# Reordering the two last leading steps and step 0 of a gated delta-rule decoder kernel

## The chip, the cores and the metric

One Trainium2 chip, all 8 of its cores. Each core runs the same program on 2 of the 16 batch elements; nothing is exchanged between cores. The metric is the device time in microseconds of the slowest core. TensorE, VectorE, ScalarE and GpSimd each run their own instruction list in order, and wait for each other by counting semaphores only; SyncE (SP) issues almost all DMAs.

## What is computed

A decoder layer with three blocks, each followed by a residual sum and a layer norm: a recurrent attention, a cross attention with a learned temperature, and a feed-forward block. The change lies in the first of them, whose core is this recurrence over 256 tokens, for 8 heads with a 128 x 128 state S:

```python
q = silu(conv(x @ Wq)); k = silu(conv(x @ Wk)); v = silu(conv(x @ Wv))     # 3 keys and values per token
q, k = l2norm(q) * d ** -0.5, l2norm(k); beta = 2 * sigmoid(x @ Wb); g = -exp(A_log) * softplus(x @ Wa + dt_bias)
def step(S, inp):
    S = S * exp(gt)[..., None, None]
    for i in range(3):
        kS = einsum('bhd,bhde->bhe', ki, S)
        S = S + bi[..., None, None] * (ki[..., None] * (vi - kS)[:, :, None, :])
    return S, einsum('bhd,bhde->bhe', qt, S)
```

## The kernel before

**Tiling.** The recurrence runs in CH = 8 chunks of TOK = 32 tokens, that is L = 96 keys per chunk. Within a chunk the 96 x 96 triangular system (I + N) is inverted: three 32 x 32 diagonal blocks per head by repeated squaring (`powers`, lv 0 to 4), one Newton correction in float32 (`error`, `refine`), and then the blocks off the diagonal (`across`, `next_blocks`, `last_block`). With the inverse R the chunk's update of the state is a handful of products: `keys` (turned keys), `values`, `from_state` (keys and queries times the state), `y` (R times the weighted right-hand side Wn), `outer` (the new state) and `outputs`.

**Software pipeline.** `step(c)` works on four chunks at once: chunk c (the state: `y`, `outer`, `outputs`), n = c + 1 (`back`: the inverse is corrected and put together, `values`, `keys`, `from_state`), m = c + 2 (`front`: the powers) and q = c + 3 (`stage`: norms, `dots`, decay-weighted blocks). Steps c = -3, -2 and -1 lead in, and run beside the last projections; each has an order of its own, written out by hand for each engine (`first_stage`, the branch `c == 1 - SLOTS` with SLOTS = 3, the branch `c == -1`). Steps 0 to 7 share one list with conditions. All of this runs once per batch element, twice per core. Between the elements lies `between(b)`, and at the end `both_tails` does the rest of the layer for both.

**What sets the order.** Every engine runs its list in the order in which the program has it; there is no scheduler. A helper begins with its semaphore waits, so whatever stands behind it on that engine waits too.

The places that the change touches, and the lines under which their instructions stand in the profile:
- GpSimd, `step`: `one_plus` (L480), `rest` (L485), `first_power` (L492), `inverse_cast` (L497), `key_roots` (L502, square roots of the key norms, used by ScalarE's `vn_out`), `diagonal` (L516); the convolution taps of `part` are L438 to L442, `squares` L449, `decays` L463 and L467.
- ScalarE, `step`: `stage_v` (L773, three activations that fill VT, the values of a chunk), `blocks` (L782), `first_turned` (L790), `power` (L801), `y_out` (L806), `vn_out` (L814).
- TensorE, `step`: projections `part` (L1188), `dots` (L1283), `powers` (L1316), `error` (L1326), `refine` (L1335), `last_block` (L1363), `y` (L1373), `outer` (L1382), `values` (L1407), `keys` (L1417), `from_state` (L1425).
- VectorE, `step`: `roots_in` (L1877 to L1884, the norms; L1882 makes bneg), `n_and_weights` (L1895), `turned` (L1903), `wn` (L1911), `power_turned` (L1933), `sums` (L1941), `weighted_keys` (L1949), `error_sum` (L1956), `inverse_turned` (L1983).

Waits that the steps below use: `powers(lv)` for lv > 1 waits for `sums(lv - 1)` and for `power_turned(lv - 1)`; `powers(1)` for `power_turned(0)` and `one_plus`; `powers(0)` for `first_turned` and `first_power`. `power_turned(lv)` waits for ScalarE's `power(lv)`, which waits for `powers(lv)`. `n_and_weights(q, g)` waits for `dots(q, g)` and reads what `roots_in` wrote. `keys(1)` waits for `weighted_keys(0)`, as both halves share bank 1; `keys(0)` of the next step waits for `weighted_keys(1)`. `wn(c, g)` waits for `from_state(g)` and `vn_out(g)`, `y(g)` for `wn(c, g)`. `error` waits for `sums(4)`, `refine` for `error_sum` and `inverse_cast`, `across` for the turned result of `refine`. `outer(g)` waits for `y_out(g)`, `values(0)` for `stage_v`. `first_turned` waits for `turned`.

TensorE's part of step 0 and later, in the order of the program before:

```python
error(); keys(0); y(0); powers(0); refine(); y(1); outer(0); powers(1); across()
dots(q, 0); norms_k(q, 0); norms_k(q, 1); norms_q(q); powers(2); outer(1); values(0)
outputs(); powers(3); next_blocks(); values(1); dots(q, 1); keys(1); last_block()
powers(4); outputs_turned(); from_state(0); from_state(1)
```

## Time and profile before

| | |
|---|---|
| median of 3 runs | 559.95 us (559.69 to 563.26) |
| the profiled execution | 559.25 us |
| its span on the slowest core (core 2) | 557.5 us |
| spans of the eight cores | 547.4 to 557.5 us |
| TensorE busy | 493.5 us (89%), 8402 matmuls |
| VectorE, ScalarE, GpSimd busy | 418.7, 353.3, 264.6 us |
| mean granted TensorE clock on core 2 | 0.954 |

The span runs from the first to the last instruction of the core; the execution's own time has what lies around it, 1.75 us more. Times in timelines count from the start of the span. A timeline row has start, length, engine, line, operation, output and inputs, their sizes, the number of instructions merged, and in brackets the idle time of the engine ahead of the row and what ended it. PEld are TensorE's weight loads, which overlap its matmuls.

The leading steps c = -2 and c = -1 and the start of step 0 lie at about 80 to 114 us in the first batch element and at about 310 to 343 us in the second, on core 2.

### The profile page before, as it was taken

How to read it: one execution, taken by the hardware profiler on the slowest of the kernel's cores; microseconds unless marked ns; L12 is line 12 of the kernel's file. 1: busy time of each engine (PE TensorE's matmuls, PEld its weight loads, DVE VectorE, ACT ScalarE, POOL GpSimd, SP SyncE). 2: the span in 40 equal slices, each digit the busy share in tenths (PEclk: the TensorE clock that was granted, in tenths of full speed). 3: DMA queues.
4: the chain of work that ended last, by engine and by line, in shares of the span. 5: the costliest groups of instructions: out<-in, count | busy, mean ns of one | idle time of the engine just before them, and what ended most of it. 6: DMA issues, size and time to landing. Idle time of an engine off the chain costs nothing.

```text
span 557.5 us, 20038 instructions; the slowest of 8 cores (547.4 to 557.5 us)
## 1 busy us (share of the span) xinstructions
PE 493.5 (89%) x8402; PEld 420.7 (75%) x8402; DVE 418.7 (75%) x1182; ACT 353.3 (63%) x957; POOL 264.6 (47%) x286
## 2 busy tenths in 40 slices
PE   6879988899899999978999888989999997888895
PEld 6758766688888888766878677878888885667774
DVE  0978996678888876086799875878888626798875
ACT  1857775566677664446678654767766547596842
POOL 1416597268666642052169846656775335000030
PEclk7979999699999999989999978989999999889999
DMA  7224295000000020003642000000000600000000
GB/s 213 76 76 151 78 275 159 3 5 3 4 4 4 4 79 9 1 0 88 232 153 76 1 4 4 4 3 4 4 6 3 228 2 2 0 1 0 1 21 19
DMA packets 7337, 27.82 MB, mean 50 GB/s; under 512 B 764, under 2 KB 3024, under 8 KB 4944
## 3 DMA queue, kind: packets, MB, share of 16 engines
q1 hardware_dynamic: 7056, 26.43, 14.6%
q8 instruction: 67, 1.10, 0.8%
q14 instruction: 22, 0.18, 0.1%
q10 hardware_dynamic: 192, 0.12, 0.1%
HBM read 24.99 MB, written 1.55 MB: 48 GB/s over the span
## 4 chain that ended last, share of the span: by engine, by line
PE 55%; DVE 20%; ACT 11%; issue 7%; POOL 4%; DMA 1%; POOLq 0%; SPq 0%; DVEq 0%; ACTq 0%
PE bank L1188 9%; DVE co L1862 6%; PE bank L1373 6%; PE bank L1425 5%; PE bank L1382 5%; PE bank L1283 4%; PE bank L1316 4%; PE bank L1407 3%; PE bank L1417 3%; PE bank L1231 2%; PE bank L1395 2%; PE bank L1326 2%; ACT state_all L722 2%; PE bank L1266 1%; ACT co L709 1%
## 5 line engine op out<-in xcount | busy, mean ns | idle before, releaser
L1188 PE MATMUL bank<-xT,w_part 128*128 128x256 f32 x512 | 123.6, 399 | 9.0 <-DVE co L1862 4.8
L1188 PEld LDWEIGHTS bank<-xT,w_part 128*128 128x128 f32 x512 | 100.1, 200 | 28.5 <-issue 9.5
L1862 DVE SCALAR_TENSOR_TENSOR co<-bank,first_table,co 128x253 f32<-128x253 f32 (+2 forms) x252 | 100.3, 472 | 27.7 <-ACT co L709 27.7
L801 ACT ACTIVATE desk<-bank 96x256 f16<-96x256 f32 x64 | 23.9, 374 | 60.3 <-PE bank L1316 60.3
L709 ACT ACTIVATE co<-bank,first_table 128x256 f32<-128x256 f32 x112 | 46.1, 486 | 24.6 <-PE bank L1188 24.5
L1933 DVE STREAM_TRANSPOSE desk<-desk 96x256 f16<-96x256 f16 x64 | 28.1, 440 | 27.3 <-ACT desk L801 27.1
L438 POOL TENSOR_TENSOR state_all<-state_all 128x512 f32<-128x512 f32 x14 | 17.7, 1267 | 64.2 <-ACT state_all L722 64.2
L516 POOL TENSOR_TENSOR r_and_v<-space,ones 32x256 f32<-32x256 f32 x48 | 34.5, 719 | 15.5 <-PE bank L1373 9.0
L1911 DVE SCALAR_TENSOR_TENSOR state_all<-bank,e_in,r_and_v 128x128 f32<-128x128 f32 x128 | 35.3, 337 | 8.5 <-PE bank L1425 8.3
L1316 PE MATMUL bank<-desk 32*32 32x64 f16 (+1 forms) x1920 | 33.1, 186 | 8.8 <-issue 3.2
L1316 PEld LDWEIGHTS bank<-desk 32*32 32x32 f16 x1920 | 23.7, 93 | 20.6 <-issue 16.8
L1373 PE MATMUL bank<-state_all,r_and_v 128*128 128x128 f32 x256 | 35.2, 282 | 1.9 <-DVE state_all L1911 1.4
L528 POOL TENSOR_TENSOR rstd<-rs_in,minus_half 128x2 f32<-128x2 f32 x16 | 11.2, 701 | 53.6 <-DVE rs_in L1972 53.6
L814 ACT ACTIVATE r_and_v<-bank,vnorm 96x128 f32<-96x128 f32 x128 | 35.0, 344 | 0.9 <-PE bank L1407 0.9
L1373 PEld LDWEIGHTS bank<-state_all,r_and_v 128*128 128x128 f32 x256 | 31.0, 191 | 2.8 <-DVE state_all L1911 1.6
L722 ACT ACTIVATE state_all<-bank,first_table 128x253 f32<-128x253 f32 (+2 forms) x84 | 32.0, 496 | 0.0
L1382 PE MATMUL bank<-state_all 96*128 96x128 f32 x224 | 31.4, 283 | 0.0
L1927 DVE SCALAR_TENSOR_TENSOR state_all<-state_all,e_in,bank 128x128 f32<-128x128 f32 x112 | 30.8, 335 | 0.3 <-PE bank L1382 0.3
L806 ACT ACTIVATE state_all<-bank 128x512 f32<-128x512 f32 x32 | 19.0, 592 | 18.1 <-PE bank L1373 18.1
L449 POOL TENSOR_TENSOR space<-space 128x1024 f32<-128x1024 f32 x12 | 22.7, 1891 | 14.4 <-ACT space L740 14.4
L1949 DVE TENSOR_TENSOR state_all<-bank,kend 96x512 f32<-96x512 f32 x32 | 21.7, 679 | 9.5 <-PE bank L1382 7.9
L1382 PEld LDWEIGHTS bank<-state_all 96*128 96x128 f32 x224 | 27.4, 193 | 0.7
(313 smaller groups left out, 1273.9 us busy)
## 6 DMA issues: line engine op xcount, KB each, us to landing
w_part<-in_w_parts SPq DMA_DIRECT2D x17, 1024.0 KB, 5.9
w_part<-in_w_parts SPq DMA_DIRECT2D x4, 256.0 KB, 7.2
w_o<-in_w_o SPq DMA_DIRECT2D x1, 1024.0 KB, 10.2
xT<-in_xT SPq DMA_DIRECT2D x2, 256.0 KB, 5.0
xwk<-in_xwk SPq DMA_DIRECT2D x1, 512.0 KB, 10.9
xwq<-in_xwq SPq DMA_DIRECT2D x1, 512.0 KB, 12.4
xwo<-in_xwo SPq DMA_DIRECT2D x1, 512.0 KB, 14.3
x_tok<-in_x SPq DMA_DIRECT2D x2, 256.0 KB, 11.1
```

The lines of the kernel that those rows point to most:

```text
L516: pool.tensor_tensor(R[r, :, BLK * k:BLK * k + BLK], rd32[r], ones[r, 0:BLK].unsqueeze(1).to_broadcast([BLK, H, BLK]), ALU.mult).then_inc( ...
L709: ins = A(co[:, i, :], src[:, j, :], ACT.Copy, scale=conv_w[:, i, CONV - 1:CONV])
L722: ins = A(tap[k][:, j, late_by:], src[:, j, 0:T - late_by], ACT.Copy, scale=conv_w[:, i, k:k + 1])
L814: ins = A(Vn[0:L, h, :], bank[6 + g][0:L, P * j:P * j + P], ACT.Copy, scale=vnorm[n % SLOTS][:, h:h + 1])
L1188: ins = MM(bank[proj_bank(b, n, q)][:, T * j:T * j + T], w_bank[e][:, q, k, DH * j:DH * j + DH], xT[:, k, :], start=(k == 0), stop=(k == K ...
L1316: ins = MM(bank[0][r, 2 * BLK * h + lo:2 * BLK * h + hi], Mp[cur][r, h], NR[cur][r, h, lo:hi], start=True, stop=True)
L1373: ins = MM(bank[6 + g][:, P * j:P * j + P], R[:, h, :], Wn[:, h, :], start=True, stop=True)
L1382: ins = MM(bank[6 + g][:, P * j:P * j + P], Ks[:, h, :], Y[0:L, h, :], start=True, stop=True)
L1862: v.scalar_tensor_tensor(o, src[:, j, 0:T - late_by], conv_w[:, tile, k:k + 1], o, ALU.mult, ALU.add).then_inc(s["tap_v"], 1)
L1911: ins = v.scalar_tensor_tensor(Wn[:, h, :], bank[6 + g][:, P * j:P * j + P], e_in[:, 0, c * H + h:c * H + h + 1], Vn[:, h, :], ALU.mult, A ...
L1927: ins = v.scalar_tensor_tensor(S[:, h, :], S[:, h, :], e_in[:, 1, c * H + h:c * H + h + 1], bank[6 + g][:, P * j:P * j + P], ALU.mult, ALU ...
L1933: v.transpose(Mp[(lv + 1) % 2], Np[(lv + 1) % 2]).then_inc(s["nm_v"], 1)
```

## The change

- TensorE: in c = -1, powers(4) goes ahead of from_state(1); in step 0, keys(0) and refine go behind y(1).
- VectorE: in c = -2, power_turned(0) goes ahead of roots_in; in c = -1, weighted_keys(0) goes ahead of n_and_weights(q, 1), and sums(4) and inverse_turned go ahead of wn(0, 1).
- ScalarE: stage_v(1) moves from the end of c = -1 into step 0, between y_out(1) and power(2).
- GpSimd: in c = -1, key_roots goes to just behind diagonal, and one_plus for chunk 2 comes from the start of step 0 to the end of c = -1.

No instruction is added or dropped.

```diff
--- before.py
+++ after.py
@@ -539,12 +539,13 @@
                         return
                     if c == -1:
                         diagonal(n)
+                        key_roots(q)
                         first_power(q)
                         rest(m)
                         inverse_cast(m)
-                        key_roots(q)
+                        one_plus(m + 1)
                         return
-                    if front:
+                    if front and c > 0:
                         one_plus(m)
                     if stage:
                         squares(b, q)
@@ -884,7 +885,6 @@
                         power(3)
                         outer_block(0, 2, 3, "r02_ps", "rf_a")
                         blocks(q)
-                        stage_v(m)
                         first_turned(q)
                         return
                     if last and more:
@@ -903,6 +903,8 @@
                         power(1)
                     if state:
                         y_out(1)
+                    if c == 0:
+                        stage_v(n)
                     if front:
                         power(2)
                     if last and not more:
@@ -1473,23 +1475,26 @@
                         pe.wait_ge(s["wt_p"], b + 1)
                         last_block()
                         keys(1)
+                        powers(4)
                         from_state(1)
-                        powers(4)
                         return
                     if back:
                         error()
                     if c == CH - 2:
                         context_rows()
-                    if back:
+                    if back and c > 0:
                         keys(0)
                     if state:
                         y(0)
                     if front:
                         powers(0)
-                    if back:
+                    if back and c > 0:
                         refine()
                     if state:
                         y(1)
+                    if c == 0:
+                        keys(0)
+                        refine()
                     if last and not more:
                         scores(0, 0)
                     if last:
@@ -1985,8 +1990,8 @@
 
                     if c == 1 - SLOTS:
                         part(b, EARLY - 1, banks=(2,))
+                        power_turned(0)
                         roots_in(q)
-                        power_turned(0)
                         n_and_weights(q, 0)
                         power_turned(1)
                         sums(1)
@@ -2013,14 +2018,14 @@
                         wn(0, 0)
                         power_turned(2)
                         sums(2)
+                        weighted_keys(0)
                         n_and_weights(q, 1)
                         power_turned(3)
                         sums(3)
-                        weighted_keys(0)
+                        sums(4)
+                        inverse_turned()
                         wn(0, 1)
-                        sums(4)
                         turned(q)
-                        inverse_turned()
                         weighted_keys(1)
                         return
                     if c > 0:
```

## Rows read from the trace of the kernel before

**Rows 1.** The page's chain that ended last, shares of the span by engine
```profile
PE 55%; DVE 20%; ACT 11%; issue 7%; POOL 4%; DMA 1%; POOLq 0%; SPq 0%; DVEq 0%; ACTq 0%
```

**Rows 2.** Timeline of TensorE, c = -2 of the second batch
```profile
310.02 1.97 PE L1188 MATMUL bank<-xT,w_part 128*128 128x256 f32 x8 [1.03 <-DVE co L1862]
...
313.42 0.41 PE L1316 MATMUL bank<-desk 32*32 32x64 f16 x24 [1.43 <-DVE desk L1933]
...
315.68 0.41 PE L1316 MATMUL bank<-desk 32*32 32x64 f16 x24
```

**Rows 3.** Timeline of VectorE, same stretch
```profile
310.47 2.25 DVE L1882 SCALAR_TENSOR_TENSOR bneg<-inv,beta_s 96x8 f32<-96x8 f32 x1
...
312.84 0.43 DVE L1933 STREAM_TRANSPOSE desk<-desk 96x256 f16<-96x256 f16 x1
...
313.20 1.08 DVE L1895 SCALAR_TENSOR_TENSOR x_both<-bank,bneg,space 96x128 f32<-96x128 f32 x4
```

**Rows 4.** Timeline of GpSimd, same stretch
```profile
311.43 1.27 POOL L439 TENSOR_TENSOR co<-co,state_all 128x512 f32<-128x512 f32 x1
...
312.94 1.26 POOL L442 TENSOR_TENSOR co<-co,state_all 128x512 f32<-128x512 f32 x1
```

**Rows 5.** Timeline of TensorE, c = -1 and step 0 of the second batch
```profile
332.68 0.69 PE L1363 MATMUL bank<-r_and_v,desk 96*32 96x32 f32 x16
...
334.89 0.98 PE L1417 MATMUL bank<-later_table,space 128*96 128x128 f32 x4 [1.51 <-DVE state_all L1949]
...
335.66 1.91 PE L1425 MATMUL bank<-state_all,space 128*128 128x128 f32 x8
...
339.21 0.70 PE L1326 MATMUL bank<-space,desk 32*32 32x32 f32 x48 [1.31 <-DVE space L1941]
...
343.33 1.06 PE L1382 MATMUL bank<-state_all 96*128 96x128 f32 x8
```

**Rows 6.** Timeline of VectorE, c = -1 of the second batch
```profile
320.90 0.12 DVE L1877 TENSOR_SCALAR epsq<-bank 128x2 f32<-128x2 f32 x1
...
332.45 1.12 DVE L1895 SCALAR_TENSOR_TENSOR w_part<-bank,bneg,space 96x128 f32<-96x128 f32 x4 [0.76 <-PE bank L1283]
...
334.16 0.67 DVE L1949 TENSOR_TENSOR state_all<-bank,kend 96x512 f32<-96x512 f32 x1
...
337.61 1.12 DVE L1911 SCALAR_TENSOR_TENSOR state_all<-bank,e_in,r_and_v 128x128 f32<-128x128 f32 x4 [2.78 <-PE bank L1425]
...
338.98 0.43 DVE L1903 STREAM_TRANSPOSE desk<-desk 96x256 f32<-96x256 f32 x1
```

**Rows 7.** Timeline of ScalarE, c = -1 and step 0 of the second batch
```profile
334.96 1.27 ACT L773 ACTIVATE space<-co 128x256 f32<-128x256 f32 x3
...
339.45 0.42 ACT L790 ACTIVATE desk<-desk 96x256 f16<-96x256 f32 x1 [3.21 <-DVE desk L1903]
...
347.37 0.38 ACT L801 ACTIVATE desk<-bank 96x256 f16<-96x256 f32 x1 [1.73 <-PE bank L1316]
```

**Rows 8.** Timeline of GpSimd, c = -1 of the second batch
```profile
338.08 0.72 POOL L492 TENSOR_TENSOR desk<-desk,ones 96x256 f16<-96x256 f32 x1 [10.42 <-PE bank L1316]
```

**Rows 9.** Timeline of TensorE, c = -1 and step 0 of the first batch
```profile
94.82 0.45 PE L1326 MATMUL bank<-space,desk 32*32 32x32 f32 x24 [2.03 <-issue]
...
107.21 0.64 PE L1417 MATMUL bank<-later_table,space 128*96 128x128 f32 x4 [0.94 <-DVE state_all L1949]
...
114.50 1.06 PE L1382 MATMUL bank<-state_all 96*128 96x128 f32 x8
```

**Rows 10.** The page's DMA queues: packets, MB, share of 16 engines
```profile
q8 instruction: 67, 1.10, 0.8%
```

**Rows 11.** Windows of core 2: us, busy (x count) by engine, granted clock, DMA
```profile
336.00:338.00 2.00, 1.90 (x32) 1.56 (x30) 0.39 (x2) 0.23 (x1) 0.00 (x0) 0.50 0.04 8
```

**Rows 12.** Timeline of VectorE of core 7, c = -1 of the second batch
```profile
321.37 0.12 DVE L1877 TENSOR_SCALAR epsq<-bank 128x2 f32<-128x2 f32 x1
```

**Rows 13.** Timeline of TensorE of core 7, step 0 of the second batch
```profile
339.96 1.06 PE L1382 MATMUL bank<-state_all 96*128 96x128 f32 x8
```

## The prediction

> **What bounds the kernel now.** I read the chain of waits first: TensorE holds 55% of it, VectorE 20% [rows 1]. That is an average over stages, so I went to the stage that the diff touches: the last two leading steps (c = -2 and -1) and step 0, run once per batch. In the timelines of the slowest core (core 2) the reader is to look at TensorE's idle times in brackets and at what ended them.
>
> In c = -2 of the second batch TensorE ends a projection at 311.99 and starts the next products of powers at 313.42, after 1.43 us of waiting for a VectorE transposition (L1933) [rows 2]. That transposition stands in VectorE's order behind the key norms, whose L1882 alone took 2.25 us and ended at 312.72 [rows 3].
>
> At the seam of c = -1 and step 0 there are three more waits. keys(1), L1417, waits 1.51 us for the weighted keys (L1949) [rows 5]; the error product, L1326, waits 1.31 us for the last sum, which VectorE runs behind wn(0,1) at 337.61 [rows 5, 6]; then keys(0) of step 0 waits for the second L1949. In the first batch the first of these is 0.94 us [rows 9]. Behind them the steps run on TensorE, so what the seam gains should stay.
>
> **The change, part by part.** All durations are of this execution (559.25 us, span 557.5); the median of the three runs is 559.95, so 0.70 is added at the end. No instruction is added, dropped or resized; no DMA is issued elsewhere, and SP's queue is unchanged.
>
> *c = -2.* power_turned(0) goes ahead of roots_in. In the second batch its input is there when VectorE is free at about 310.0, so powers(1) follows the projection's end at 311.99 rather than 313.42: 1.43 us. Only part of it survives, since powers(2) needs the next transposition, which stands behind the L1895 group, and that behind roots_in. L1882 ends at 312.72 as before (see below); the L1895 group then starts at 312.84 rather than 313.20, takes 1.08, and transposition and sum (some 0.4 each) end at about 314.7. powers(2) starts there, not at 315.68 [rows 2, 3]: **0.95 us**. In the first batch the loads of later weights run beside it and a block of TensorE's code may land no sooner than before; there I bound the gain by 0 and 0.95 and take 0.5.
>
> Why L1882 should end where it did: it ends as GpSimd's L439 does (311.43 + 1.27 = 312.70) and reads two tensors in SBUF, as L439 does [rows 3, 4]. Moved behind a 0.43 us transposition it reaches VectorE at about 310.9, still 1.8 us ahead of that end. Should it come after 312.94, it would wait for L442 as well, 1.26 us more. The Trainium skill (SBUF — State Buffer, the single rule on the shared port pair) states this as an exclusive lock: a VectorE instruction with two SBUF inputs and a GpSimd one that reads SBUF block each other for the whole instruction, and the earlier one wins. By that rule a later roots_in could meet one GpSimd instruction more, a rival below; the trace agrees that L1882 is blocked.
>
> *End of c = -1.* weighted_keys(0) moves into the 0.76 us in which VectorE idled ahead of the second L1895 group at 332.45; it takes 0.67, so it is hidden [rows 6]. On a core with less idle there, that group comes up to 0.6 later. keys(1) then follows L1363's end at 333.37 without a wait. powers(4) needs the sums that were done when L1949 began, 334.16: it runs 334.3 to 334.7 (24 small products, 0.41 [rows 2]). from_state(1), now queued behind powers(4), runs 334.7 to 335.75 if it takes 1.06 us, as eight products do at 343.33 [rows 5]. sums(4) and inverse_turned lie beside it. wn(0,1) ends at 336.9 (1.12), turned at 337.3 (0.43), first_turned on ScalarE at 337.75 (0.42); before it ended at 339.87 [rows 6, 7].
>
> *Step 0.* error and y(0) (0.70 and 1.06) run from 335.75 to 337.55, beside that chain. Then powers(0) to 338.2, y(1) to 339.2, keys(0) and refine to 340.1 (some 0.9). outer(0) starts at 340.1 instead of 343.33 [rows 5]: 3.2 us. If from_state(1) runs at half speed, as it did (1.91 [rows 5], granted clock 0.50 [rows 11], the lower of the two levels), 0.85 of it is lost: 2.4. On core 7, at full clock throughout, the L1895 group comes 0.6 later and the sums end at 332.6; the same steps from there put outer(0) at 338.15 against 339.96 [rows 13]: 1.8. Ends 1.8 and 3.2; I take **2.6**. In the first batch L1949 ended at about 107.2, so the sums were done at 106.5; the same steps give powers(4) to 107.1, from_state to 108.15, wn 109.3, turned and first_turned 110.1, powers(0) 110.5, y(1) 111.5, keys and refine 112.3, against 114.50 [rows 9]: **2.2** (bounds 1.8 and 2.4).
>
> *What I cost at nothing.* stage_v(1) (three activations, 1.27 us) leaves c = -1, where 3 us of idle followed it, for the place ahead of power(2), where ScalarE idled 1.73 us [rows 7]; without that cover power(2) and everything behind it is 1.27 late in each batch. On GpSimd key_roots(2), whose input has long been there, moves into an idle stretch of 10.42 us [rows 8]; first_power, rest, inverse_cast and one_plus then follow at once, each some 0.7, and are done before powers(0) and refine ask. refine behind y(1) delays across, but across waits for outer(0) and powers(1) in any case; what is late next is powers(0)'s wait for first_turned, 0.2 us.
>
> Sum: 0.5 + 0.95 + 2.2 + 2.6 = 6.25. 559.25 - 6.25 = 553.0, with 0.70 for the median **553.7 us**.
>
> **Rivals.**
> *The half-clock stretches shrink too.* From the norms of c = -1 to outer(0) core 7 takes 339.96 - 321.37 = 18.59 us in the second batch, core 2 343.33 - 320.90 = 22.43 [rows 5, 6, 12, 13]; the difference of 3.84 is mostly clock. The waits that go are just ahead of the half-speed rows. If they take these rows with them, the second batch saves 3.84 + 1.8 = 5.64 instead of 2.6, 3.04 more: 550.7. Against it: a stretch at half speed in the first batch follows the pause at 94.82, which stays.
> *The gain is half.* The code pause of 2.03 us ended at 94.82 inside a group that waits for nothing [rows 9]; TensorE's code arrives in 67 packets of 16 KB [rows 10]. If a denser order meets such a pause of about 1 us once per batch, and c = -2 gives nothing in the first batch, 6.25 - 2.0 - 0.5 leaves 3.75: 556.2. For it: the change moves such a pause, it removes none. Against: step 0 gets no denser than steps 1 to 4, whose products of this kind follow each other in nearly the same order. The Trainium skill (Runtime: NRT & Kernel Launch, on instruction fetch) has blocks of 16 KiB, 256 instructions, whose cost is mostly hidden; by that the pause would be nothing and the sum stands, but the 2.03 us shows one not hidden.
> *The norms miss their gap.* If L1882 reaches VectorE after 312.94, it waits for L442 too, 1.26 us per batch [rows 4], and the path behind it with it: 553.7 + 2.5 = 556.2. For it: it is blocked there now. Against: the 1.8 us of room; powers(0) would have to be that late.
> *Given back.* If step 0 waits for something unmoved (GpSimd's decays or diagonal), outer(0) comes early and step 1 does not: 559.9.
> *Slower.* Two code blocks end between keys(1) and outer(0). If the denser order outruns both, two pauses of 2.03 follow, and the clock drops behind them, at core 7's against core 2's price of 3.84. The stretch is then 18.59 - 1.8 + 4.06 + 3.84 = 24.7 against core 2's 22.43: 2.3 more, 4.6 in two batches, less 1.45 for c = -2: 559.95 + 3.15 = 563.1; with 3.84 for one more stretch in a later step, 566.9. It decides where a pause of 2 us first stands between keys(1) and outer(0).
>
> **How the numbers follow.** Forecast 0.52 (own range 551.5 to 556), shrinking clock stretches 0.18, half gain 0.19, late norms 0.03, given back 0.02, slower 0.06. A measurement of this kernel tells about 1% from no change: faster means below 554.35, slower above 565.55. Faster: 0.65 of 0.52, all of 0.18, a tenth of 0.19, together 0.54. Slower: half of the last, 0.03. The rest is 0.43. The range runs from 549.8, the second case with one group of eight products at full instead of half speed in the first batch too (1.91 less 1.06), to 558.5, where of the 6.25 only 1.45 is left: c = -2 alone. Above it lie the last two cases.
>
> **What would show it.** Right: powers(1) of c = -2 without a wait; powers(2) there waiting for VectorE's sum; keys(1) directly behind L1363; powers(4) ahead of from_state(1); outer(0) 2 to 4 us nearer to the norms of c = -1 in both batches and every core; step 1 after outer(0) as long as before; L773 in front of power(2) with no TensorE wait for ScalarE behind it. Wrong: L1882 ending with L442; a new pause put down to issue between keys(1) and outer(0); half-speed rows longer than before; step 1 later by what outer(0) gained.

## The result and the profile after

| | before | after |
|---|---|---|
| times | 559.69 to 569.08 us, median 563.26 (5 runs) | 551.17 to 567.87 us, median 554.6 (5 runs) |
| profiled execution | 559.25 us, span 557.5 | 552.17 us, span 550.4 (core 4) |

The changed kernel takes 0.986 of the time before, 95% interval 0.981 to 0.991 (in some runs part of the chip ran below full clock for long stretches: the ratios leave such runs out, and of a profile with such cores the others are read, unless the text names the clock). By the 1% that the prediction set as its bound that is faster, and the profiled executions differ by 7.08 us where 6.25 were forecast.

The page's chain first, shares by engine; before, VectorE held 20% [rows 1]:

```profile
PE 59%; DVE 15%; ACT 11%; issue 8%; POOL 5%; DMA 1%; POOLq 0%; SPq 0%; DVEq 0%; ACTq 0%
```

This is another core than before (4 in place of 2). Over the eight cores VectorE's share runs from 15% to 20% before and from 15% to 23% after, so the five points show nothing of the change, and only the stage itself does. In c = -2 of the second batch, the timeline of TensorE on the slowest core (core 4; all TensorE lines are 2 higher now, VectorE's 5, ScalarE's 1):

```profile
308.54 1.97 PE L1190 MATMUL bank<-xT,w_part 128*128 128x256 f32 x8 [1.03 <-DVE co L1867]
310.44 0.41 PE L1318 MATMUL bank<-desk 32*32 32x64 f16 x24
...
313.25 0.41 PE L1318 MATMUL bank<-desk 32*32 32x64 f16 x24 [0.48 <-DVE desk L1946]
```

powers(1) follows its projection without the 1.43 us of [rows 2], and powers(2) now waits 0.48 for VectorE's sum, as forecast. VectorE and GpSimd in the same stretch:

```profile
308.50 0.43 DVE L1938 STREAM_TRANSPOSE desk<-desk 96x256 f16<-96x256 f16 x1
...
309.31 1.94 DVE L1887 SCALAR_TENSOR_TENSOR bneg<-inv,beta_s 96x8 f32<-96x8 f32 x1
...
311.37 1.12 DVE L1900 SCALAR_TENSOR_TENSOR x_both<-bank,bneg,space 96x128 f32<-96x128 f32 x4
```

```profile
309.95 1.27 POOL L439 TENSOR_TENSOR co<-co,state_all 128x512 f32<-128x512 f32 x1
```

bneg (L1887 here) again ends as L439 does: 309.31 + 1.94 = 311.25 beside 309.95 + 1.27 = 311.22. The transposition ahead of it cost the norms nothing.

The seam in the second batch, TensorE of core 4, against [rows 5]:

```profile
327.93 0.69 PE L1365 MATMUL bank<-r_and_v,desk 96*32 96x32 f32 x16
328.55 0.64 PE L1419 MATMUL bank<-later_table,space 128*96 128x128 f32 x4
329.88 0.47 PE L1318 MATMUL bank<-desk 32*32 32x32 f16 x24 [0.68 <-DVE desk L1946]
330.28 1.16 PE L1427 MATMUL bank<-state_all,space 128*128 128x128 f32 x8
331.37 0.70 PE L1328 MATMUL bank<-space,desk 32*32 32x32 f32 x48
332.00 1.16 PE L1375 MATMUL bank<-state_all,r_and_v 128*128 128x128 f32 x8
333.54 0.37 PE L1318 MATMUL bank<-desk 32*32 32x32 f16 x24 [0.39 <-ACT desk L791]
...
335.66 1.16 PE L1384 MATMUL bank<-state_all 96*128 96x128 f32 x8
```

keys(1) (L1419) stands directly behind L1365. Two short waits are left, 0.68 us of powers(4) for the third sum and 0.39 of powers(0) for first_turned. From VectorE's first norm at 318.46 to outer(0) (L1384) at 335.66 this core takes 17.20 us, where it took 21.27 before, and core 2 22.43 [rows 5, 6]. ScalarE's moved stage_v (L774):

```profile
337.96 1.29 ACT L774 ACTIVATE space<-co 128x256 f32<-128x256 f32 x3
339.84 0.38 ACT L802 ACTIVATE desk<-bank 96x256 f16<-96x256 f32 x1 [0.59 <-PE bank L1318]
```

It fills what was an idle 1.73 us [rows 7], and 0.59 is still left ahead of power(2).

For all cores I use two stretches, read from the timelines as VectorE's and TensorE's rows above: **A**, from the end of VectorE's last convolution tap in c = -2 to the first norm of c = -1, and **B**, from there to outer(0). "Steps 1 to 7" is from y(0) of step 1 to y(0) of step 7. Means over eight cores, in us:

| | A, first batch | B, first | A, second | B, second | steps 1 to 7, first |
|---|---|---|---|---|---|
| before | 12.43 | 22.70 | 11.04 | 20.50 | 102.85 |
| after | 12.53 | 19.86 | 10.07 | 17.11 | 101.86 |

The four changes add up to -7.1 us, about what the time lost. From outer(0) to y(0) of step 1 both batches take 0.2 us more, and steps 1 to 7 up to 1.0 less, so nothing was given back.

Not all of B is the change's doing. TensorE's order is the same up to the end of last_block (L1363 before, L1365 after); the first product that moves stands behind it. Cut there, B has these means:

| | ahead of the cut, first batch | behind it, first | ahead, second | behind, second |
|---|---|---|---|---|
| before | 12.95 | 9.75 | 10.73 | 9.77 |
| after | 12.57 | 7.29 | 10.09 | 7.02 |

The seam itself gained 2.46 and 2.75 us. The other 0.38 and 0.64 lie ahead of every moved product, where TensorE waits at most 0.23 us for another engine in the second batch of either kernel. There the kernel before has a pause of 1.04 to 1.10 us put down to issue on cores 2, 3, 4 and 6, with half-speed products behind it, and the changed kernel half-speed products on core 5 alone. Two kernels below that keep the old seam (before_paced and c2_only) take 10.02 and 10.28 us ahead of the cut in the second batch, so nothing shows that these 0.64 us are the change's.

Three things ask for a reason: A of the first batch gained nothing; behind the cut the second batch gained 2.75 us, though on the three cores at full clock (0, 1 and 7) only 1.6 to 1.9; and it is not plain which of the moves did it.

### The profile page after: what moved, and what is told of

It reads as the page before. It is cut to its first block, busy times and chain, and to the rows that moved or that the text cites. A ratio compares the mean times of both kernels' runs of the same rounds, so it can differ in the third digit from the quotient of the medians.

```text
span 550.4 us, 20040 instructions; the slowest of 8 cores (541.7 to 550.4 us)
## 1 busy us (share of the span) xinstructions
PE 491.1 (89%) x8402; PEld 418.5 (76%) x8402; DVE 417.0 (76%) x1182; ACT 352.5 (64%) x957; POOL 264.6 (48%) x286
## 4 chain that ended last, share of the span: by engine, by line
PE 59%; DVE 15%; ACT 11%; issue 8%; POOL 5%; DMA 1%; POOLq 0%; SPq 0%; DVEq 0%; ACTq 0%
PE bank L1190 10%; PE bank L1375 6%; PE bank L1427 5%; PE bank L1384 5%; PE bank L1285 5%; PE bank L1318 4%; DVE co L1867 3%; PE bank L1409 2%; PE bank L1419 2%; PE bank L1233 2%; PE bank L1328 2%; ACT state_all L723 2%; PE bank L1268 2%; PE bank L1397 2%; ACT co L710 1%
## 5 line engine op out<-in xcount | busy, mean ns | idle before, releaser
L1190 PE MATMUL bank<-xT,w_part 128*128 128x256 f32 x512 | 121.0, 392 | 10.5 <-DVE co L1867 4.8
L1190 PEld LDWEIGHTS bank<-xT,w_part 128*128 128x128 f32 x512 | 98.1, 196 | 29.6 <-issue 11.2
L1375 PE MATMUL bank<-state_all,r_and_v 128*128 128x128 f32 x256 | 37.3, 292 | 1.5 <-DVE state_all L1916 1.5
L1375 PEld LDWEIGHTS bank<-state_all,r_and_v 128*128 128x128 f32 x256 | 32.5, 199 | 2.5 <-DVE state_all L1916 1.7
L1384 PE MATMUL bank<-state_all 96*128 96x128 f32 x224 | 31.3, 283 | 0.0
L807 ACT ACTIVATE state_all<-bank 128x512 f32<-128x512 f32 x32 | 18.9, 592 | 17.1 <-PE bank L1375 17.1
L1384 PEld LDWEIGHTS bank<-state_all 96*128 96x128 f32 x224 | 27.3, 192 | 0.8
```

The lines of the kernel that those rows point to most:

```text
L1190: ins = MM(bank[proj_bank(b, n, q)][:, T * j:T * j + T], w_bank[e][:, q, k, DH * j:DH * j + DH], xT[:, k, :], start=(k == 0), stop=(k == K ...
L1375: ins = MM(bank[6 + g][:, P * j:P * j + P], R[:, h, :], Wn[:, h, :], start=True, stop=True)
L1384: ins = MM(bank[6 + g][:, P * j:P * j + P], Ks[:, h, :], Y[0:L, h, :], start=True, stop=True)
```

## The experiments

**Which edit pays where.** Three kernels, each with a part of the change.

seam_only, the changed kernel with one edit undone:

```diff
-                        power_turned(0)
                         roots_in(q)
+                        power_turned(0)
```

> The changed kernel with only the c = -2 edit undone (VectorE's power_turned(0) behind roots_in again). Two stretches are read, as means over the eight cores: A from the end of VectorE's last convolution tap in c = -2 to the first norm of c = -1 (first batch 12.4 us before and 12.5 after, second batch 11.04 before and 10.07 after), B from there to outer(0) (first batch 22.7 and 19.9, second 20.5 and 17.1). Theory (the edits add up, and c = -2 pays in the second batch alone): A of the second batch back at 11.0, B of the second batch 17.1 and of the first about 20, time about 1.0 us over the changed kernel, 553.2. Rival (the c = -2 edit makes c = -1 start in a better place, so part of B is its doing): A 11.0 and B of the second batch 18 or more.

Measured: ratio to before 0.985 [0.979, 0.992]. B 17.29 in the second batch and 19.94 in the first, as in the changed kernel (7.14 behind the cut in the second): the seam's gain is the seam's own. In time the edit of c = -2 does not show. A of the second batch was 11.38 as a mean, but 10.06 to 13.17 over the cores. In this run and the next two the granted clock stood at 0.81 for some microseconds shortly ahead of c = -2 on part of the cores; here its mean over the 15 us ahead was 0.89 to 0.91 on cores 0 to 3 and 0.95 on core 5, where the kernel before and the changed one had 1.00 on all eight. On cores 4, 6 and 7, at 1.00, A was 11.22 to 11.25, about the 11.0 of the theory. What a shift of the engines against each other does, cores 1 and 2 show; VectorE, one row each:

```profile
306.88 0.22 DVE L1887 SCALAR_TENSOR_TENSOR bneg<-inv,beta_s 96x8 f32<-96x8 f32 x1
...
305.15 2.64 DVE L1887 SCALAR_TENSOR_TENSOR bneg<-inv,beta_s 96x8 f32<-96x8 f32 x1
```

and GpSimd's taps on the same two cores:

```profile
307.18 1.27 POOL L438 TENSOR_TENSOR state_all<-state_all 128x512 f32<-128x512 f32 x1
...
305.27 1.28 POOL L438 TENSOR_TENSOR state_all<-state_all 128x512 f32<-128x512 f32 x1
306.50 1.27 POOL L439 TENSOR_TENSOR co<-co,state_all 128x512 f32<-128x512 f32 x1
```

On core 1 bneg was through, in 0.22 us, before the taps began, and A was 10.06 without the edit. On core 2 the taps began 0.12 after the row of bneg, which then ended with the second of them, 2.64 us later. So the same list of instructions loses 1.4 us or nothing by a shift of some tenths. The Trainium skill (SBUF — State Buffer, the single rule on the shared port pair) has the two engines lock each other out for a whole instruction, the one that issues first holding the ports. That VectorE is locked out agrees with the 2.64 us; that it stayed out through two GpSimd instructions in a row, and lost although its row begins first, is what the trace adds.

c2_only, the kernel before with the same edit alone:

```diff
                         part(b, EARLY - 1, banks=(2,))
+                        power_turned(0)
                         roots_in(q)
-                        power_turned(0)
```

> The kernel before with only the c = -2 edit. Theory: A of the second batch 10.07 instead of 11.04, B unchanged at about 20.5; A of the first batch moves by what the code pauses do and not by the edit, 12.4 within 1 us; time 1.0 us under the kernel before. Rival (the first batch pays too, and the changed kernel only had bad luck there): A of the first batch 11.5 or less.

Measured: ratio 0.996 [0.991, 1.002]; A of the second batch 10.57 as a mean (10.15 to 10.81), not 10.07; A of the first 12.02, with cores at 10.30 and at 14.22. On cores 4 and 5, the two at clock 1.00 through the 15 us ahead of the second c = -2, A was 10.28 and 10.15, so there the edit saved most of its 0.97; the others stood at 0.89 to 0.95 and had 10.61 to 10.81. B was not unchanged either: 19.37 in the second batch and 24.61 in the first, with no edit at the seam. Behind the cut the second batch took 9.09 where the kernel before took 9.77, with half-speed products on two cores instead of five. So the price of the old seam itself differs by 0.7 us from one execution to another, and 2.75 is the gain against one of them. The same c = -2 stands in pe_dve_only, the next kernel, and VectorE on its core 1 shows where the edit saves less:

```profile
303.82 0.44 DVE L1936 STREAM_TRANSPOSE desk<-desk 96x256 f16<-96x256 f16 x1 [1.16 <-ACT desk L801]
...
304.65 1.23 DVE L1885 SCALAR_TENSOR_TENSOR bneg<-inv,beta_s 96x8 f32<-96x8 f32 x1
```

Here ScalarE's power(0) was late, and VectorE stood 1.16 us ahead of the transposition (1.29 on core 1 of c2_only) with the norms queued behind it. Behind it stands TensorE. The projection ahead of powers(0) took 2.39 us on this core, with the granted clock at 0.82 to 0.86, and ScalarE had waited 1.19 us for an earlier one:

```profile
300.50 2.39 PE L1188 MATMUL bank<-xT,w_part 128*128 128x256 f32 x8
302.82 0.37 PE L1316 MATMUL bank<-desk 32*32 32x32 f16 x24
```

```profile
299.87 0.84 ACT L709 ACTIVATE co<-bank,first_table 128x256 f32<-128x256 f32 x2 [1.19 <-PE bank L1188]
```

In the changed kernel the same eight products took 1.99 us on every core, and VectorE never waited for this transposition in the second batch. The edit puts the norms behind a wait for ScalarE, and through it for TensorE; my step c = -2 had that input there in time. This is the cost that the edit adds, and it is paid where TensorE comes late. With TensorE at full clock c = -2 gave its gain in this run too: cores 4, 5 and 7 had A at 10.08 to 10.26.

pe_dve_only, the changed kernel with ScalarE's and GpSimd's moves undone:

```diff
                         diagonal(n)
-                        key_roots(q)
                         first_power(q)
                         rest(m)
                         inverse_cast(m)
-                        one_plus(m + 1)
+                        key_roots(q)
...
-                    if c == 0:
-                        stage_v(n)
```

(stage_v stands ahead of first_turned again, and one_plus at the start of step 0.)

> The changed kernel with ScalarE's stage_v(1) and GpSimd's key_roots and one_plus where they stood before; TensorE's and VectorE's new orders stay. Theory (those moves fill idle time and are worth nothing by themselves): B of the second batch 17.1 within 0.3, of the first about 20, time as the changed kernel within 0.5 us. Rival (stage_v in front of first_turned now stands on the path, because turned comes earlier): B longer by up to 1.27 us in each batch, time up to 2.5 us longer.

Measured: ratio 0.986 [0.978, 0.995], B 17.25 in the second batch (7.09 behind the cut) and 18.93 in the first, profiled execution 553.03 us. These moves are worth nothing that these runs show, as the prediction had it: the whole gain is TensorE's and VectorE's order.

**What the first batch loses.** In the first batch 4 MB of later weights are loaded beside these stages. The timeline of TensorE on core 5 of the changed kernel, c = -2:

```profile
82.25 0.70 PE L1190 MATMUL bank<-xT,w_part 128*128 128x256 f32 x2
86.56 2.72 PE L1190 MATMUL bank<-xT,w_part 128*128 128x256 f32 x6 [3.60 <-issue]
```

Two products of a projection, 3.60 us of nothing that the profile can name, then the other six. In the trace's packets the next 16 KB of code ran from 84.29 to 85.22, and TensorE went on 1.35 us later. That is so everywhere: all 37 pauses over 0.4 us that are put down to issue between 74 and 120 us, on the eight cores of both kernels, end 1.28 to 1.60 us after a 16 KB packet of the instruction queue, so I call them code pauses. Cores 3, 4 and 7 had such a pause of 2.0 to 3.1 us in the same projection, and in the kernel before cores 0, 3, 4 and 6 one of 1.7 to 2.4.

On cores 0, 2, 4 and 6 of the changed kernel a code pause of 0.95 to 2.05 us stood ahead of powers(0) of this step, and there the edit's own cost is paid as well. VectorE on core 2:

```profile
81.00 0.44 DVE L1938 STREAM_TRANSPOSE desk<-desk 96x256 f16<-96x256 f16 x1 [1.78 <-ACT desk L802]
```

The four cores waited 0.68, 1.78, 1.38 and 0.68 us so. With a pause of 2.05 us at this place A is 12.24 in both kernels (core 1 before, core 2 after): the edit gives nothing there. The two kernels below move the loads only (several statements to a line here; the lines of the second batch's first weights and input, which move along, left out):

```diff
-            for dst, src in late_loads:
-                sp.dma_start(dst, src).then_inc(s["late"], 16)
-            load_x(0, x_tok[:], "res_in")
-            load_context(0)
+            after_step(0); load_weights(1, 0)
+            after_step(1); late(0)
+            after_step(2); late(1, 2)
+            after_step(3); late(3); load_turned(1)
+            after_step(4); late(4, 5, 6, 7); load_x(0, x_tok[:], "res_in"); load_context(0)
```

after_paced:

> The changed kernel with the loads that SyncE issues during the first batch's leading steps (the later weights, the second batch's first weights, context and input, some 4 MB) issued one group at a time behind steps 0 to 4 of the first batch. Theory (the first batch gives nothing in c = -2, and is 5 us longer from tap to outer(0) than the second, because TensorE waits for its code beside these loads): A of the first batch falls from 12.5 to about 10.3 on all cores, B from 19.9 to about 17.3, so A + B from 32.4 to about 27.6; steps 1 to 7 of the first batch 0 to 2 us longer, as loads now lie beside them; time 549 us. Rival (the first batch's pauses come from something else that it alone has, such as code that is fetched for the first time): A + B stays near 32, time 552 or more.

before_paced:

> The kernel before with the same loads moved behind steps 0 to 4. Theory: A of the first batch about 11.2 and B 20.5, as the second batch has them, so A + B 31.7 instead of 35.1, and the change then pays in the first batch what it pays in the second, 4.0 us between the two kernels with moved loads. Rival: A + B of the first batch stays at 35, or the change pays there no more than the 2.7 us that it pays beside the loads.

| first batch | A | B | steps 1 to 7 | profiled execution |
|---|---|---|---|---|
| before_paced | 11.04 (11.02 to 11.05) | 21.06 | 105.27 | 559.13 |
| after_paced | 10.08 (10.07 to 10.09) | 18.13 | 105.28 | 552.90 |

The same place of c = -2 in after_paced, core 5 (its lines are 11 higher):

```profile
81.20 0.41 PE L1329 MATMUL bank<-desk 32*32 32x64 f16 x24 [0.26 <-DVE desk L1957]
81.54 1.99 PE L1201 MATMUL bank<-xT,w_part 128*128 128x256 f32 x8
83.47 0.37 PE L1329 MATMUL bank<-desk 32*32 32x32 f16 x24
```

The pause is gone on all eight cores, A has the second batch's values to 0.01 us in both kernels, and the change is worth 0.96 there. So the 0.96 was there in the first batch too, and the code pauses beside the loads covered it. In A + B the change gains 3.9 us without the loads and 2.7 with them. The second batch of the same two kernels is a second measure of the seam: B 19.47 and 17.45, behind the cut 9.45 and 7.06, so 2.4 us there. The forecast of time failed: the kernels got no faster, as steps 1 to 7 grew by 2.4 and 3.4 us with the loads beside them.

**Which part of the seam.** One of its three parts undone at a time.

step0_old: keys(0) ahead of y(0) and refine ahead of y(1), as before.

```diff
-                    if back and c > 0:
+                    if back:
                         keys(0)
...
-                    if c == 0:
-                        keys(0)
-                        refine()
```

> The changed kernel with TensorE's order of step 0 as before (keys(0) ahead of y(0), refine ahead of y(1)). Theory (keys(0) waits for the second weighted_keys, which ends some 0.9 us after wn(0,1)): B of the second batch 18.3 instead of 17.1, with the wait on keys(0). Rival (the parts are worth a third of 2.0 us each, whatever the others do): 17.8. Rival (this part is worth nothing, as y(0) waits for wn in any case): 17.1.

Measured on cores 2 and 3: B 18.22 and 18.06, against 17.1, and behind the cut 8.06 and 7.92 against 7.02, with every product of the stretch at full speed and, on core 2, the wait that was named:

```profile
331.34 0.64 PE L1419 MATMUL bank<-later_table,space 128*96 128x128 f32 x4 [1.51 <-DVE state_all L1951]
```

The theory held: this part is worth 0.9 to 1.1 us.

last_sum_old:

```diff
-                        powers(4)
                         from_state(1)
+                        powers(4)
...
-                        sums(4)
-                        inverse_turned()
                         wn(0, 1)
+                        sums(4)
                         turned(q)
+                        inverse_turned()
```

> The changed kernel with powers(4) behind from_state(1) and sums(4) and inverse_turned behind wn(0,1), as before. Theory (error waits for sums(4) behind wn(0,1) again, about 0.9 us): B of the second batch 18.0, with error waiting for VectorE's L1941 of before. Rival (a third of 2.0): 17.8. Rival (worth nothing, since y(0) waits for wn(0,1) anyway or the wait only moves to first_turned): 17.1.

Measured: B 16.72 on core 1, and 19.22, 18.68, 18.73, 18.93, 18.94 on cores 0, 2, 3, 6 and 7. Part of the difference lies ahead of the cut, where the five had longer code pauses; behind it core 1 took 6.94 us and the five 8.32 to 8.41. Core 1, TensorE from the error product on:

```profile
334.73 0.70 PE L1328 MATMUL bank<-space,desk 32*32 32x32 f32 x48 [1.34 <-DVE space L1946]
335.36 1.16 PE L1375 MATMUL bank<-state_all,r_and_v 128*128 128x128 f32 x8
336.44 0.37 PE L1318 MATMUL bank<-desk 32*32 32x32 f16 x24
336.74 1.16 PE L1375 MATMUL bank<-state_all,r_and_v 128*128 128x128 f32 x8
```

Core 0, the same rows:

```profile
331.96 0.70 PE L1328 MATMUL bank<-space,desk 32*32 32x32 f32 x48 [1.31 <-DVE space L1946]
332.59 1.43 PE L1375 MATMUL bank<-state_all,r_and_v 128*128 128x128 f32 x8
333.96 0.40 PE L1318 MATMUL bank<-desk 32*32 32x32 f16 x24
334.29 2.08 PE L1375 MATMUL bank<-state_all,r_and_v 128*128 128x128 f32 x8
```

Both wait 1.3 us for the last sum. On core 1 that costs nothing: powers(0) behind y(0) no longer waits for first_turned, so the wait has only moved, and outer(0) comes as early as in the changed kernel. On core 0 y(0) and y(1) take 1.43 and 2.08 us for 1.16 (1.16 to 1.54 and 2.08 on the five), and the windows of core 0 have the granted clock (third from the end, ahead of DMA share and GB/s) at 0.66 in this stretch:

```profile
334.00:338.00 4.00, 4.00 (x67) 3.71 (x67) 1.01 (x3) 1.53 (x4) 2.26 (x2) 0.66 0.02 4
```

That is part 1.2 and part 2.4 GHz. On core 1 the rival "worth nothing" held; on the five others none of the three numbers did. The wait is worth nothing by itself, and 1.4 us by what the clock does behind it. Why core 1 kept its clock is not shown; its code pauses ahead of the cut were shorter too, 0.52 and 0.22 us against 0.77 to 1.17 and 0.50 to 0.77.

keys_old:

```diff
                         sums(2)
-                        weighted_keys(0)
                         n_and_weights(q, 1)
                         power_turned(3)
                         sums(3)
+                        weighted_keys(0)
```

> The changed kernel with weighted_keys(0) behind sums(3) again, as before. Theory (keys(1) waits for it by about 0.9 us, and powers(4), from_state(1) and wn(0,1) come later with it): B of the second batch 18.0 on cores at full clock, up to 2 us more where the wait is followed by half-speed rows. Rival (the wait only moves, as the one of the last sum did, which is worth nothing at full clock): 16.7.

Measured on cores 4 and 5: B 18.57 and 18.89. Core 5:

```profile
328.97 0.97 PE L1419 MATMUL bank<-later_table,space 128*96 128x128 f32 x4 [1.37 <-DVE state_all L1954]
329.87 0.40 PE L1318 MATMUL bank<-desk 32*32 32x32 f16 x24
330.20 2.08 PE L1427 MATMUL bank<-state_all,space 128*128 128x128 f32 x8
332.20 0.82 PE L1328 MATMUL bank<-space,desk 32*32 32x32 f32 x48
```

The wait of 1.37 us is back, and half-speed rows behind it. Behind the cut cores 4 and 5 took 8.71 and 8.90 us against 7.02. Less the excess of those rows (on core 5 2.08 for 1.16, 0.97 for 0.64, 0.82 for 0.70) they took 7.2 and 7.5. So this part is worth an estimated 0.2 to 0.5 us at full clock, nearer to the rival than to the theory, and the rest is the clock. No core ran this stretch at full clock throughout.

**Whether the waits make the clock drop.** before_filled puts products into an unused bank where TensorE waits; they compute nothing that is used.

```diff
                         last_block()
+                        pe.wait_ge(s["norm_v"], 4 * (CH * b + q) + 2)
+                        for _ in range(7):
+                            MM(bank[5][:, 0:P], ones[:], ones[:], start=True, stop=True)
                         keys(1)
```

(7 more ahead of error and 4 ahead of keys(0) of step 0.)

> The kernel before with products into an unused bank put into TensorE's waits at the seam: 7 ahead of keys(1) of c = -1, 7 ahead of error and 4 ahead of keys(0) of step 0. They add work and no result. Clock theory (the waits let TensorE's clock drop on some cores, and this is the part of the gain beyond 2.0 us): B of the second batch falls from a mean of 20.5 towards the 18.7 of the cores at full clock, and its spread over the cores (18.6 to 22.4) shrinks under 1 us. Rival (the half-clock rows have another cause, ahead of these waits): B stays at a mean of 20.5 or more with the same spread.

Measured: ratio 1.002 [0.997, 1.006]; B of the second batch 20.38 as a mean, 18.56 on core 3 and 19.90 to 20.90 on the others. So the time did not follow the theory, but the speed of the products did, and with it the spread: behind the cut all eight cores took 9.61 us, where the kernel before took 8.69 to 12.02. Core 2, which had from_state(1) at 1.91 us [rows 5]:

```profile
323.67 1.83 PE L1477 MATMUL bank<-ones 128*128 128x128 f32 x14
325.34 0.60 PE L1417 MATMUL bank<-later_table,space 128*96 128x128 f32 x4
325.77 1.06 PE L1425 MATMUL bank<-state_all,space 128*128 128x128 f32 x8
```

```profile
323.00:327.00 4.00, 4.00 (x70) 3.79 (x67) 1.48 (x4) 3.17 (x8) 0.00 (x0) 1.00 0.02 4
```

Granted clock 1.00, where it was 0.50 [rows 11]. On all eight cores of the second batch from_state(1), y(0) and y(1) took 1.06, 1.06 and 1.16 us; in the kernel before five of the eight had at least one of them at 1.7 to 2.1. The gain was eaten by the filling itself (1.83 us into a wait of 1.4) and, on six cores, by a code pause (0.85 us on this one) that fell into powers(3), where the kernel before had none.

before_filled_less, with 4, 4 and 1 products:

> The kernel before with fewer added products in TensorE's three waits at the seam (4, 4 and 1 in place of 7, 7 and 4, since seven took 1.83 us and overran waits of 1.4 us). Clock theory: from_state(1), keys(0) and y(0) of step 0 run at full speed on every core of the second batch (from_state(1) 1.06 us, not 1.91), and B is 18.7 on each core without a new code pause, where the kernel before had 18.6 to 22.4. Rival: half-speed rows remain on some cores, B 20.5 as a mean.

Measured on cores 2 to 5: from_state(1), y(0) and y(1) again at full speed, but B 19.37, 20.72, 21.52 and 18.89: now code pauses of 0.9 to 1.5 us stood in across, ahead of the filled waits, and on cores 3 and 4 half-speed rows followed these pauses, on core 4 into keys(1) (0.85 us for 0.64). Here half speed followed stops of TensorE for data and for code. The 18.7 was not reached on any of them. Behind the cut the four took 8.44, 8.80, 9.30 and 8.62 us; three of them are thus about as short as the kernel before is at full clock (8.69 to 8.80). So the filling does give back what the clock cost behind these waits, and the miss lies ahead of them.

**Loads in pieces.** If whole loads hold up code, smaller ones might not: mostly 256 KB behind each of four events of a step, from step 0 to step 6. The loop that issues them (the pieces themselves left out):

```diff
+            for (n, v), load in zip(events, loads):
+                sp.wait_ge(s[n], v)
+                load()
```

> The changed kernel with the same 4 MB, and the 1 MB of the second batch's next weights, cut into pieces of mostly 256 KB, one behind each of about four events of a step (first product of y, both outer products, last turned keys) from step 0 to step 6 of the first batch. Theory (TensorE waits for code where a large load is in flight; with whole loads moved behind steps 0 to 4 the first batch's A + B fell to 28.2 but its steps 1 to 7 grew from 101.9 to 105.3): A 10.1, B 18 and A + B 28 as with the moved loads, and steps 1 to 7 at 98.5 to 100, as in the second batch, so the first batch gains 5 to 7 us on the changed kernel; time 546 to 548 us. Rival (any byte loaded beside the steps costs the same, however it is cut): A + B 28, steps 1 to 7 again 105, time 551 to 553.

Measured on cores 4 and 5: A 10.1 on both, B 17.4 and 16.9 in the first batch, steps 1 to 7 108.1 and 103.5. That decides nothing, so the same kernel was run again.

> The kernel with the loads in pieces once more, since seven of its eight cores ran below full clock in the first run and the one that did not (core 5) took 463.2 us from the first batch's tap to the end of its span, against 467.7 in the changed kernel. Theory (pieces cost less than whole loads, beside the leading steps and beside steps 1 to 7 together): time 548 us, ratio to the kernel before 0.975 to 0.98, first batch A + B 27.2 and steps 1 to 7 at 104 or less. Rival (what the first batch gains ahead of step 1 is given back in steps 1 to 7, where the loads now are): steps 1 to 7 at 105 or more, ratio 0.986 as the changed kernel.

Measured: ratio 0.985 [0.979, 0.990], the changed kernel's own; A 10.08, B 18.11, steps 1 to 7 106.0. The rival holds: what the first batch gains ahead of step 1, it gives back. In steps 1 to 7 TensorE's idle time (gaps over 0.15 us) is 2.1 us longer than in the changed kernel (8.0 against 5.9, means over cores) and the same instructions take 2.0 longer (98.0 against 96.0). On core 3 the waits view (total us, times, longest) has it ahead of powers, L1338 there:

```profile
PE bank L1338 <- issue: 3.3, 2, 2.3
```

No version of these beats the changed kernel.

## Why the prediction held, and where it did not

*c = -2, second batch* (0.95): 0.97 measured on every core, by the steps that were named. But it hangs on TensorE, and through it ScalarE, being in time, which the sum did not say: where TensorE ran below full clock ahead of it, c2_only got 0.2 to 0.4 of it, and seam_only had all of it on one core without the edit.

*c = -2, first batch* (0.5, between 0 and 0.95): this step failed in its value. The mean moved by +0.10. The reason given for the lower bound, code that lands no sooner beside the loads, is what the moved loads showed: without them 0.96. Four cores also paid the wait for ScalarE that the edit adds, 0.68 to 1.78 us, which the sum had at nothing.

*Seam, second batch* (2.6, bounds 1.8 and 3.2): B gained 3.39 as a mean, of it 2.75 behind the cut, which is what the term was worked out for. At full clock the 1.8 of core 7 was right: 1.86 there, 1.6 to 1.9 on cores 0, 1 and 7. The rest is a half-speed term that the working had only as a loss (0.85 if from_state(1) stays at half speed). In the second batch of the changed kernel none of the eight cores has from_state(1), y(0) or y(1) at half speed; before, they took 0.92 us per core more than at full speed. That 2.6 comes so near to 2.75 is in part luck, since it was chosen between two bounds and the old seam's price moves with the execution: against 9.09 (c2_only) the gain is 2.0, against 9.45 (before_paced) 2.4. The first rival (half-clock stretches shrink too) had the rows behind the waits right. Its 5.64 us is near core 2's own 5.13 (22.43 to 17.30), but 2.21 of these lie ahead of the waits that went, and it took the worst core's price for all.

*Seam, first batch* (2.2): 2.84 in B, 2.46 behind the cut. The excess of the same three products fell from 1.01 to 0.46 us per core, which the working did not have.

*The three waits.* I let each stand for its own part of one chain. Undone singly, the order of step 0 is worth 0.9 to 1.1 us, the weighted keys an estimated 0.2 to 0.5 and the last sum 0 at full clock, together no more than 1.6 where all three at once gave 1.6 to 1.9; the last sum is worth 1.4 us where half speed follows its wait, which my sum did not have.

*Moves priced at nothing* (ScalarE's, GpSimd's): nothing measured.

The sum came to 6.25. The stretches that it was worked out for gained 6.08: 0.6 too much was forecast in the first batch's c = -2 and 0.4 too little at the seam. The total is nearer than the parts because they miss on opposite sides. The other 1.02 of the 7.1 lies ahead of the cut and is not shown to be the change's. Of the rivals, the half gain by code pauses describes the first batch's c = -2; no pause over 0.7 us stood between keys(1) and outer(0) on any core in either batch, and the slower case did not come. Late norms were not seen as priced (bneg ending with L442), but their kin was, in c2_only and in the first batch of the changed kernel: norms behind a wait for ScalarE.

## What to carry to other kernels

Price a wait of TensorE twice: once by the chain behind it, where it may only move, and once by the speed of the products that follow it on the cores that lose their clock there; the second can be the larger. A transposition moved ahead of work that doesn't need it puts that work behind the transposition's own input, so look at how late that input can come on other cores, and at a lower clock. Cut the stretch that you compare at the first instruction that moved; what differs ahead of it is not the edit's. And before you expect a gain beside large loads, look for "issue" pauses there: where TensorE waited 2 us for its code, the earlier operand bought nothing here.

## What the hardware showed unasked

- TensorE stopped for up to 3.60 us inside a group that waits for nothing, while its next 16 KB of code came late beside the weight loads; with the loads moved, the same place had no pause on any core. In the first batch TensorE went on 1.28 to 1.60 us after a 16 KB code packet in each of 37 pauses. The Trainium skill (Runtime: NRT & Kernel Launch, on instruction fetch) has the fetch hidden by the issue of instructions; these rows differ, and here they decide.
- A 0.22 us VectorE instruction took 2.64 us beside two GpSimd taps in a row.
- 18 products that compute nothing kept from_state(1), y(0) and y(1) at 1.06 to 1.16 us on all eight cores, where the kernel before had up to 2.08 on five cores.
- Loads of 4 MB cost the first batch about the same time beside the leading steps, beside steps 1 to 7, whole or in pieces: A + B and steps 1 to 7 together took 134.3, 133.5 and 134.2 us.
